# A graph attention layer: gathers bounded by the table's end, with foreign edge slots given an index past it

### Which function is being tuned?

```python
def reference(x, src, dst, edge_attr_64, W_node, W_edge, a):   # x 50000x128, 50000 edges sorted by dst
    h = relu(layernorm(x))                                     # H = 4 heads of 32
    h = (h @ W_node.T).reshape(50000, 4, 32)
    e = (edge_attr_64 @ W_edge.T).reshape(50000, 4, 32)
    att = sum(concatenate([h[src], h[dst], e], -1) * a, -1)
    att = where(att > 0, att, 0.2 * att)
    m = maximum(segment_max(att, dst), 0.0)
    ex = exp(att - m[dst])
    denom = segment_sum(ex, dst) + (num_edges - deg)[:, None] * exp(-m)
    w = ex / denom[dst]
    return x + segment_sum(w[:, :, None] * h[src], dst).reshape(50000, 128)
```

### Which lines change?

An edge slot whose relative node number is below 0 or above 99 belongs to another unit (`foreign`). Its gather index gets 2^20 added, which is past the table of 50,000 rows, and each gather carries the bound N - 1 with out-of-bounds indices not treated as an error: such rows are not fetched. `xs` is cleared once, so that slots that were never written hold zeros; later they hold rows of an earlier step. The windows of `dst` are now fetched before those of `src`, and the gather indices are made after `rel_col`.

```diff
--- before.py
+++ after.py
@@ -402,6 +402,7 @@
     COPIED, STORED = SUMMED + 1, SUMMED + 2
     AHEAD = 3
     HC = D + H
+    SKIPPED = 1 << 20
 
     UC, UP = 4, UNITS // 4
     BL = 125
@@ -485,6 +486,7 @@
         rel_bf = early_table([UP, UC, P], bf16)
         order = early_table([UP, UC, P - 1])
         inside = early_table([UP, UC * P])
+        foreign = early_table([P, UNITS])
 
         inversions = sb("inversions", [UP, 1])
         from_first = sb("from_first", [UP, 1])
@@ -558,6 +560,7 @@
         rel_loaded = [sem(f"rel_loaded{i}") for i in range(GB)]
         rel_ready, srcf_ready, rel_turned, src_turned = sem("rel_ready"), sem("srcf_ready"), sem("rel_turned"), sem("src_turned")
         cols_ready = sem("cols_ready")
+        foreign_steps, xs_clear = sem("foreign_steps"), sem("xs_clear")
         att_blocks, w_products, w_ready = sem("att_blocks"), sem("w_products"), sem("w_ready")
 
         src_gathered = [sem(f"src_gathered{i}") for i in range(GB)]
@@ -730,7 +733,7 @@
                                       in_offset=bass.IndirectOffsetOnAxis(ap=block_i[:, c:c + 1], axis=0)
                                       ).then_inc(blocks_loaded, 16)
             gp.wait_ge(firsts_ready, 1)
-            for table, window, loaded in ((src, src_win, src_win_loaded), (dst, dst_win, dst_win_loaded)):
+            for table, window, loaded in ((dst, dst_win, dst_win_loaded), (src, src_win, src_win_loaded)):
                 for c in range(UC):
                     gp.indirect_dma_start(out=window[:, c, :], out_offset=None, in_=table.rearrange("(e a) -> e a", a=1),
                                           in_offset=bass.IndirectOffsetOnAxis(ap=first_i[:, c:c + 1], axis=0)
@@ -740,13 +743,15 @@
                 b, us = place(s)
 
                 wait(gp, idx_ready, s.turns(GB, 1, 1))
+                if s.turn is None and s.at == 0:
+                    gp.wait_ge(xs_clear, 1)
 
                 wait(gp, src_relu, s.value(1, 1 - GB))
                 gp.sem_inc(gathers_begun, 1)
                 for i, u in enumerate(range(us.start, us.stop)):
                     gp.indirect_dma_start(out=xs[:, s.at % GB, i, :], out_offset=None, in_=x,
-                                          in_offset=bass.IndirectOffsetOnAxis(ap=idx[:, b, u:u + 1], axis=0)
-                                          ).then_inc(src_gathered[s.at % GB], 16)
+                                          in_offset=bass.IndirectOffsetOnAxis(ap=idx[:, b, u:u + 1], axis=0),
+                                          bounds_check=N - 1, oob_is_err=False).then_inc(src_gathered[s.at % GB], 16)
 
             def step(t, at):
                 if t.turn is None and at == 0:
@@ -764,6 +769,7 @@
             dve.wait_ge(dst_loaded, 16)
             nc.vector.tensor_copy(pivot[:, :], dst_a[:, :].rearrange("p (c e) -> p c e", c=BC)[:, :, BL - 1]).then_inc(pivots_cast, 1)
             nc.vector.memset(moments[:, :, :, :, :, :].rearrange("p b u a c m -> p (b u a c m)"), 0.0)
+            nc.vector.memset(xs[:, :, :, :].rearrange("p g u d -> p (g u d)"), 0.0).then_inc(xs_clear, 1)
             nc.vector.memset(headmask[:, :], 0.0).then_inc(pre, 1)
             dve.wait_ge(pre, 1)
             for h in range(H):
@@ -801,14 +807,6 @@
             dve.wait_ge(pre, 6 + 2 * UC)
             nc.vector.tensor_scalar(first_i[:, :], first[:, :], float(E - P), None, ALU.min).then_inc(firsts_ready, 1)
 
-            dve.wait_ge(src_win_loaded, 16 * UC)
-            nc.vector.tensor_copy(src_winf[:, :, :], src_win[:, :, :]).then_inc(srcf_ready, 1)
-            dve.wait_ge(src_turned, 1)
-            nc.vector.tensor_copy(src_col[:, :], p_z[:, 0:UNITS]).then_inc(cols_ready, 1)
-            dve.wait_ge(cols_ready, 1)
-            for b in range(2):
-                nc.vector.tensor_copy(idx[:, b, :], src_col[:, b * BU:(b + 1) * BU]).then_inc(idx_ready, 1)
-
             dve.wait_ge(dst_win_loaded, 16 * UC)
             nc.vector.tensor_tensor(dst_rel[:, :, :], dst_win[:, :, :],
                                     unit_node0[:, :].unsqueeze(2).broadcast_to([UP, UC, P]), ALU.subtract).then_inc(rel_ready, 1)
@@ -818,7 +816,19 @@
             nc.vector.tensor_tensor(same[:, :, 1:P], dst_rel[:, :, 1:P], dst_rel[:, :, 0:P - 1], ALU.is_equal).then_inc(same_ready, 1)
             dve.wait_ge(rel_turned, 1)
             nc.vector.tensor_copy(rel_col[:, :], p_src[:, :, :].rearrange("p u e -> p (u e)")[:, 0:UNITS]).then_inc(cols_ready, 1)
+            dve.wait_ge(cols_ready, 1)
+
+            nc.vector.tensor_scalar(foreign[:, :], rel_col[:, :], NT - 0.5, None, ALU.is_gt).then_inc(foreign_steps, 1)
+            dve.wait_ge(foreign_steps, 1)
+            nc.vector.scalar_tensor_tensor(foreign[:, :], rel_col[:, :], -0.5, foreign[:, :], ALU.is_lt, ALU.max).then_inc(foreign_steps, 1)
+            dve.wait_ge(src_win_loaded, 16 * UC)
+            nc.vector.tensor_copy(src_winf[:, :, :], src_win[:, :, :]).then_inc(srcf_ready, 1)
+            dve.wait_ge(foreign_steps, 2)
+            dve.wait_ge(src_turned, 1)
+            nc.vector.scalar_tensor_tensor(src_col[:, :], foreign[:, :], float(SKIPPED), p_z[:, 0:UNITS], ALU.mult, ALU.add).then_inc(cols_ready, 1)
             dve.wait_ge(cols_ready, 2)
+            for b in range(2):
+                nc.vector.tensor_copy(idx[:, b, :], src_col[:, b * BU:(b + 1) * BU]).then_inc(idx_ready, 1)
 
             def edges_held(n):
 
@@ -1183,16 +1193,16 @@
             nc.tensor.matmul(p_h[:, 1, H:2 * H], w_edge_sb[:, :, :].rearrange("p a k -> p (a k)"), att_block[:, 2, :],
                              start=True, stop=True).then_inc(w_products, 1)
 
+            pe.wait_ge(rel_ready, 1)
+            for c in range(UC):
+                last = nc.tensor.transpose(p_src[:, :, :].rearrange("p u e -> p (u e)")[:, c * UP:(c + 1) * UP],
+                                           dst_rel[:, c, :], ident[0:UP, 0:UP])
+            last.then_inc(rel_turned, 1)
             pe.wait_ge(srcf_ready, 1)
             for c in range(UC):
                 last = nc.tensor.transpose(p_z[:, c * UP:(c + 1) * UP],
                                            src_winf[:, c, :], ident[0:UP, 0:UP])
             last.then_inc(src_turned, 1)
-            pe.wait_ge(rel_ready, 1)
-            for c in range(UC):
-                last = nc.tensor.transpose(p_src[:, :, :].rearrange("p u e -> p (u e)")[:, c * UP:(c + 1) * UP],
-                                           dst_rel[:, c, :], ident[0:UP, 0:UP])
-            last.then_inc(rel_turned, 1)
             pe.wait_ge(w_ready, 4)
 
             pe.wait_ge(cols_ready, 2)
```

### Where does the old version spend its time?

The page is one execution under the profiler, slowest core; times in us unless marked ns, Lnnn a source line. Parts: engine busy times, 40 slices in busy tenths (PEclk is TensorE's granted clock), DMA queues, the critical chain, the costliest instruction groups (busy, mean ns, idle before and its releaser), DMA issues.

```text
span 764.4 us, 22138 instructions
## 1 busy us (share of the span) xinstructions
PE 670.2 (88%) x5575; PEld 593.1 (78%) x5575; DVE 599.6 (78%) x2577; ACT 580.2 (76%) x1676; POOL 534.7 (70%) x521
## 2 busy tenths in 40 slices
PE   1117898999899989989989999989999999989987
PEld 1017888888788878878878988879888798878864
DVE  3234569897988987987988998789798888978893
ACT  0036988789789878878878998879898798879632
POOL 3577777777777777777777777777777777777000
PEclk9999988999999998989989999989999999999998
DMA  1446776567677667776667777767876757676133
GB/s 31 72 123 145 170 168 148 149 169 182 155 168 175 167 153 176 182 172 156 167 157 172 179 177 186 182 157 172 186 174 177 179 151 189 167 171 163 47 92 77
DMA packets 211713, 118.14 MB, mean 155 GB/s; under 512 B 86619, under 2 KB 203388, under 8 KB 211568
## 3 DMA queue, kind: packets, MB, share of 16 engines
q1 hardware_dynamic: 194672, 82.96, 43.9%
q0 software_dynamic: 16896, 33.58, 20.0%
HBM read 89.68 MB, written 26.76 MB: 152 GB/s over the span
## 4 chain that ended last, share of the span: by engine, by line
PE 36%; DMA 14%; issue 13%; POOL 12%; DVE 11%; ACT 9%; SPq 4%; POOLq 0%; ACTq 0%; DVEq 0%
POOL xs L747 11%; DMA xs<-in_x_dram,idx 9%; PE p_out L1210 8%; PE p_out L1213 7%; PE p_h L1230 7%; PE p_att L1253 4%; ACT rs L1122 3%; ACT rn L1126 3%; PE p_src L1261 3%; PE p_att L1248 2%; PE p_node L1266 2%; DVE moments L866 2%; PE p_h L1236 2%; DMA same_as_before_scratch<-hs 1%; DVE moments L862 1%
## 5 line engine op out<-in xcount | busy, mean ns | idle before, releaser
L747 POOL DMA_INDIRECT xs<-in_x_dram,idx x500 | 518.9, 1038 | 156.7 <-issue 144.6
L1122 ACT ACTIVATE rs<-xs,negmean 128x128 f32<-128x128 f32 x500 | 160.6, 399 | 137.4 <-DVE negmean L876 129.2
L862 DVE BATCH_NORM_STATS2 moments<-xs 128x6 f32<-128x128 f32 x500 | 134.2, 283 | 86.5 <-DMA xs<-in_x_dram,idx 79.3
L1213 PEld LDWEIGHTS p_out<-v,mask 128*100 128x100 f32 x944 | 123.4, 174 | 65.5 <-issue 64.7
L1126 ACT ACTIVATE rn<-xn,negmean 100x128 f32<-100x128 f32 x500 | 158.8, 394 | 0.0
L1230 PE MATMUL p_h<-w_h,rsT 128*128 128x132 f32 x1000 | 146.0, 293 | 8.9 <-ACT efT L1159 8.9
L1210 PE MATMUL p_out<-xn,ident 100*100 100x512 f32 x236 | 133.4, 648 | 18.5 <-ACT o L1145 18.1
L1230 PEld LDWEIGHTS p_h<-w_h,rsT 128*128 128x128 f32 x1000 | 133.3, 205 | 9.5 <-issue 9.3
L866 DVE BATCH_NORM_STATS2 moments<-xn 100x6 f32<-100x128 f32 x500 | 120.9, 275 | 12.6 <-DMA xn<-in_x_dram 12.5
L1213 PE MATMUL p_out<-v,mask 128*100 128x128 f32 x944 | 129.4, 282 | 0.0
L1253 PE MATMUL p_att<-w_tgt,rnT 128*100 128x4 f32 x1000 | 107.8, 231 | 0.0
(11 more groups left out here) (121 smaller groups left out, 760.7 us busy)
## 6 DMA issues: line engine op xcount, KB each, us to landing
xn<-in_x_dram SPq DMA_DIRECT2D x125, 200.0 KB
out_dram<-o SPq DMA_DIRECT2D x125, 200.0 KB
ef<-in_edge_attr_dram SPq DMA_DIRECT2D x500, 32.0 KB
rel_row<-relative_node_scratch SPq DMA_DIRECT2D x125, 100.0 KB
xs<-in_x_dram,idx POOLq DMA_INDIRECT x500
same_as_before_scratch<-hs SPq DMA_DIRECT2D x4, 252.0 KB
flags<-same_as_before_scratch SPq DMA_DIRECT2D x25, 40.3 KB
hs<-in_dst_dram SPq DMA_DIRECT2D x1, 195.3 KB
```

What stands on the lines that cost most here:

```text
L747: gp.indirect_dma_start(out=xs[:, s.at % GB, i, :], out_offset=None, in_=x, in_offset=bass.IndirectOffsetOnAxis(ap=idx[:, b, u:u + 1], axis=0)
L862: nc.vector.bn_stats(flat[:, u, 0, :], xs[:, s.at % GB, i, :]).then_inc(stats_raw, 1)
L1122: last = nc.scalar.activation(rs[:, s.at % SHORT, i, :], xs[:, s.at % GB, i, :], ACT.Relu, scale=2.0, bias=negmean2[:, s.at % SHORT, i, 0:1])
L1213: last = nc.tensor.matmul(sums_bank[0:NT, i, :], mask[:, s.at % SHORT, i, :], v[:, s.at % SHORT, i, :], start=False, stop=i == GU - 1)
```

### What were the times without the change?

| | before |
|---|---|
| time, median of 3 runs | 768.02 us (764.0 to 771.59) |
| span of the profiled execution | 764.4 us |
| busy: PE, PEld, DVE, ACT, POOL | 670.2, 593.1, 599.6, 580.2, 534.7 us |
| gathers (L747), 500 of them | 518.9 us busy, 1038 ns mean, 156.7 us idle before them |
| software queue of DMA (the gathers) | 16,896 packets, 33.58 MB, 20.0% of 16 engines' span |
| hardware queue of DMA | 194,672 packets, 82.96 MB, 43.9% |
| chain that ended last | PE 36%, DMA 14%, issue 13%, POOL 12%, DVE 11%, ACT 9% |

### What happened to the run time?

New time over old: 1.042, so slower.

The changed kernel takes 799.64 us (median of 4 runs, 798.3 to 801.1) against 766.11 us before, measured beside it: ratio 1.042, 95% interval 1.038 to 1.047, so 33.5 us slower.

What follows compares the result with a forecast made beforehand. The prediction took GpSimd's 500 back-to-back row gathers to bound the kernel, with TensorE close behind. It summed 768 + 4 (later start) + 13 (bound) = 785 us, range 742 to 850.

Steps and rivals of the forecast that it cites:

- GpSimd bounds the kernel where the change acts.: Edge loop: 500 row gathers run back to back on GpSimd, 670 us, with some 12 us of waits for other engines.
- The saving lies mostly off the path.: Row gathers: leaving out about 28 of 128 rows saves some 7 MB of 33.6 MB, but bytes are not GpSimd's cost.
- The bound's price: Row gathers: comparing indices with the bound adds 27 ns to each of 500 gathers, 13 us in all.
- The later start: Start phase: the first gather comes 4 us later, and the kernel's end moves by as much.
- The way to the other side: Gather loop: skipped rows save descriptors, gathers shorten towards 0.74 us, giving 740 us; faster by over 1% had chance 0.30.
- ceiling of 64 us: Gather loop: most that shorter gathers could save before TensorE's 4.85 us step limits, 125 x 0.51 us; about half likely.
- The sum: Whole kernel: 768 us before, plus 4 for the start and 13 for the bound, gives 785 us.

### Why was the prediction right on the direction and range and too low on the size?

**The main cause.** The change made the kernel slower because the bound lengthens the instruction that sets its pace. GpSimd issues 500 indirect DMAs back to back; the bound takes each from 947 to 999 ns, and with the bound alone, no index changed, the kernel took 791.1 us against 765.36, 25.7 of the 33.5 us. The new start phase alone took 771.91 us, 6.6 us more. The rows that are no longer fetched gave nothing back. Why the bound takes 52 ns stays open.

**"GpSimd bounds the kernel where the change acts."** Right. The trace before showed it by the idle time: of 156.7 us ahead of the gathers, 144.6 were the issue pause of 0.30 us and only some 12 were waits for other engines: 4.6 ahead of the first gather, and the rest of 0.30 us each, no longer than the pause itself. With three gathers in place of four in each step the kernel took 732.02 us, 39.9 less than with four and the same start, and GpSimd then waited 109.5 us for ScalarE.

**"The saving lies mostly off the path."** Right. With every row skipped the gather queue moved 1.06 MB in place of 33.58, and the kernel took 800.48 us, as long as the changed one. The Trainium skill, "DMA: Bandwidth & Descriptors", section "SWDGE vs HWDGE vs iDMA", says that for a DMA issued from GpSimd the descriptors are computed by software on GpSimd. The traces agree in what they show: the bound's cost lies in GpSimd's instruction, and the instruction's time, 999 ns with all, 100 or no rows fetched, did not move with the bytes.

**The bound's price: the step that was mis-sized.** The prediction took a tenth of the 0.27 us by which the 125-row window gathers exceed the 128-row ones, 27 ns or 13 us for 500. Measured were 52 ns in the median, and 25.7 us in the run with the bound alone. The two kinds of gather differ in more than one thing, so their difference could not set the price; the tenth had no row behind it. That the sum came out slower rests on the path being right; that it came as near as 15 us, and inside a range as wide as 742 to 850 us, is in part luck.

**The later start: also mis-sized, and for another reason.** The prediction put the first gather 4 us later, from the source windows being issued last and the cleared tile. It was 6.8 us later in the profiled execution of the changed kernel, and 4.7 to 5.3 us later in the three other runs with the same start phase, so no single execution sizes it. Two parts are steady. The first window is fetched 1.9 to 2.2 us later in all four, close to the 2.19 us clearing of `xs` ahead of it, so next to none of the clearing is hidden. And from the landing of the windows to the first gather it is 7.1 us in all four against 3.3, 3.8 us more, as VectorE and TensorE make `rel_col` and `foreign` before they turn to the sources. What varies is when the windows land, 34.2 to 36.3 us against 33.3. VectorE found the source windows there when it came to them, so their place at the end was not what held the first gather. The prediction did not price the longer chain. That the shift would reach the end in full fits what was measured: with the new start alone the kernel took 6.6 us more, with an interval of 3 to 15 us.

**The way to the other side.** It was that a skipped row saves its descriptor, the gather shortens towards 0.74 us and the loop runs up to TensorE's step of 4.85 us. It fell at its first link. The gather took 999 ns with none, 28 or all 128 rows skipped, and the packets do not show the descriptor saved: for each skipped row 4 bytes still move, in place of 512. Its ceiling of 64 us was not reached either: with a quarter of the gathers really gone, the kernel was 39.9 us faster.

**The sum.** 768 + 4 + 13 gave 785 us; with the measured terms, 766.1 + 6.6 + 25.7 = 798.4, against 799.64.

### What carries over to other kernels?

Where one engine issues back to back, price a change by that instruction's own time times its count, and look for what the change adds to the instruction before what it saves in transfer: here 52 ns x 500 outweighed 7 MB, which were worth nothing. A busy share of 70% can be a bound engine: look at what ended its idle time, and if that is its own issue pause, it has no slack. The shares of the chain that ended last (PE 36%, POOL 12% before) do not show it. Leaving out rows that a later mask drops anyway saved only transfer, and here the issue was the limit.

### What did the runs show of the hardware?

An indirect DMA of 128 rows of 512 bytes occupied GpSimd for 947 ns without a bound and 999 ns with one (medians), and with the bound the time was the same whether it fetched 128, 100 or no rows. The number of packets of the queue stayed at 16,896 in all of these: a row past the bound left 4 bytes of its 512 in its packet. Whether the 52 ns go with the number of indices was not tried.

The transfer's own size shows in the packets, and hardly in the long waits. With no row fetched a data packet of the gathers took 15 ns in the median in place of 212, and the last packet of a gather ended some 1.8 us after GpSimd's instruction in place of 2.3 (medians). But the chain still has waits of several us from the last gather of a group to its landing:

```profile
650.32 1.00 POOL xs L752
651.62 4.41 DMA xs<-in_x_dram,idx
```

Before, with all rows fetched, such pieces of the chain were 4.22 and 4.37 us long. What they consist of stays open.

The slow gathers, up to 2.3 us, which lift the mean some 90 ns above the median, are not due to the gathers' own traffic: mean less median was 91 ns before and 103 ns (1102 - 999) with no row fetched. In the traces they coincide with work of VectorE. Before, 145 gathers ran while VectorE made some of the product `v` (L902), and these took 258 ns more than the median on average; the 355 others took 23 ns more. So 37 of the 45 us above the median lie beside that one line, as here:

```profile
398.55 0.69 DVE L902 TENSOR_TENSOR v<-hs,wcol 128x512 f32<-128x512 f32 x1
398.62 1.44 POOL L747 DMA_INDIRECT xs<-in_x_dram,idx  x1 [0.30 <-issue]
```

No run took the two apart, so that VectorE is the cause is not shown.

The Trainium skill, "DMA: Bandwidth & Descriptors", section "Issuing engines are not separate DMA queues", says that the time on the sequencer that it takes to initiate a DMA "is usually small relative to the DMA itself". For these gathers the time on GpSimd was not small: 1.34 us in the mean, pause included, beside 2.3 us (median) from the end of the instruction to the last packet. It decided, as 500 issues fill 670 of the 764.4 us before, and without the transfers the bounded kernel was no faster.
